# Eight post-norm blocks on one core each: the last block's passage between its FFNs in two halves, transposes tile by tile, and block 1's attention two to four up groups later

## What was changed

- Last block: its passage into FFN 2 is cut into tiles 0 and 1 (`part` 0) and tiles 2 and 3 (`part` 1). The first eight up groups run for 256 columns of `part` 0 and then for those of `part` 1, into eight PSUM banks; the remaining groups of that stage use eight banks too.
- Blocks 2 to 6: `TC` is scaled once, 512 columns wide, two chunks by ScalarE and six by VectorE (before: three and five, in 384 and 128 columns). `normal_c` of tiles 1 and 2 comes one tile step later. Four receptance groups instead of three stand at the passage, and from block 3 on the last key and value groups go to PSUM banks 0 and 3, and the receptance groups start at other banks.
- Blocks 0 and 1: the TensorE transposes go tile by tile, each tile as soon as its `z` is written. Block 1's attention steps lie two to four units later (`PLAN`). In block 0 the first tile is normalized before the last tile's statistics, and the first weight load waits for the second tile of `x`.
- End of the last block: the root of the final layer norm is taken by ScalarE (Ln, Exp) instead of VectorE's Newton steps.

```diff
...
@@ -72,12 +72,12 @@
                     r=[0] * 8, t=[0] * 8, o=[0] * 8, nw=0, zb=0, tb=0, sums=0, fr=[0] * 8,
                     add=[0] * 4, x=0)
     if b == 1:
-        return dict(bn=[0, 1, 2, 3], rs=4, z=[5, 5, 6, 6], tr=7,
-                    mix=[7 + n // 2 for n in range(16)] + [17 + 2 * c for c in range(8)],
-                    k=[16 + 2 * c for c in range(8)], v=[17 + 2 * c for c in range(8)],
-                    r=[32 + c // 4 for c in range(8)], t=[32 + c // 4 for c in range(8)],
-                    o=[34 + i // 2 for i in range(8)], nw=38, zb=38, tb=41, sums=42,
-                    fr=[64 + i + 2 * (i // 4) for i in range(8)], add=[41, 42, 43, 44], x=45)
+        return dict(bn=[2, 3, 5, 7], rs=8, z=[9, 9, 10, 10], tr=11,
+                    mix=[11 + n // 2 for n in range(16)] + [19 + 2 * c for c in range(8)],
+                    k=[18 + 2 * c for c in range(8)], v=[19 + 2 * c for c in range(8)],
+                    r=[34 + c // 4 for c in range(8)], t=[34 + c // 4 for c in range(8)],
+                    o=[36 + i // 2 for i in range(8)], nw=40, zb=40, tb=42, sums=43,
+                    fr=[64 + i + 2 * (i // 4) for i in range(8)], add=[42, 43, 44, 45], x=46)
     base = 128 if b == 2 else 64
     p = dict(k=KU[:7] + [43 if b == 2 else 47], v=[u + 1 for u in KU[:7]] + [44 if b == 2 else 48], o=[base + 12 + 2 * i + i // 4 for i in range(8)],
              nw=base + 28, zb=base + 28, tb=base + 33, sums=base + 34,
@@ -91,8 +91,7 @@
     else:
         p.update(bn=[0, 1, 2, 3], rs=5, z=[6, 6, 7, 7], za=[7, 7, 8, 8], tr=11,
                  mix=[11 + 5 * n // 6 for n in range(24)],
-                 r=[48] * 3 + [64 + 2 * (c - 3) for c in range(3, 8)],
-                 t=[64, 64] + [65 + 2 * (c - 3) if c > 3 else 65 for c in range(2, 8)])
+                 r=[48] * 4 + [67, 69, 71, 72], t=[64, 64, 65, 66, 68, 70, 72, 73])
     return p
 
 
@@ -122,7 +121,8 @@
     return 24 * b + 8 * MIX_ORDER[b].index(s) + c + 1
 
 
-TURN_ACT, TURN_DVE = (0, 1, 2), (4, 5, 6, 3, 7)
+TURN_ACT, TURN_DVE = (0, 1), (4, 5, 6, 2, 3, 7)
+UP_ORDER = (4, 0, 5, 6, 1, 2, 3, 7)
 O_ORDER = [(hf, j) for hf in range(2) for j in range(TT)]
 
 
...
@@ -329,6 +330,12 @@
                 k = 4 + (i % 2 if b == 2 and 20 <= i < 28 else i % 4)
                 if b == 0 and (20 <= i < 24 or 28 <= i < 32):
                     k = i % 4
+                if b >= 3 and 20 <= i < 28:
+                    k = 4 + (i + 2) % 4
+                if b >= 3 and i in (18, 19):
+                    k = 3 * (i - 18)
+                    banks[b, i] = k, (v_d, 8 * (b - 1) + 5 + k)
+                    continue
                 banks[b, i] = k, last.get(k)
                 last[k] = drained(b, i)
                 if b == 2 and i == 19:
@@ -343,6 +350,14 @@
 
         def turned_of(b):
             return TB if b == 0 else TC
+
+        def turned_part(b, part):
+            if b < NB - 1:
+                return d_trC, 64 * (b + 1), 0, 512
+            return (d_trL if part else d_trC), (32 if part else 64 * b + 32), 256 * part, 256
+
+        def up_bank(pos, m):
+            return ps[m % 8 if STAGES[pos] == (NB - 1, 1) else m % 4]
 
 
         def tensor(pe):
@@ -352,15 +367,16 @@
                     pe.wait_ge(prev[0], prev[1])
                 return ps[k]
 
-            def transposes(out, src, cp):
-                v = out[:].bitcast(BF16)
-                for c in range(2):
-                    for j in range(TT):
-                        o = 512 * c + 128 * j
-                        ins = pe.transpose(v[:, o:o + 128],
-                                           src[j][:, 128 * (2 * cp + c):128 * (2 * cp + c + 1)],
-                                           ident[:])
-                return ins
+            def transposes(b, i0, ready, done):
+                outs = [enter(b, i0 + cp)[:].bitcast(BF16) for cp in range(4)]
+                for j in range(TT):
+                    pe.wait_ge(ready, 4 * b + j + 1)
+                    for c in range(KT):
+                        o = 512 * (c % 2) + 128 * j
+                        ins = pe.transpose(outs[c // 2][:, o:o + 128],
+                                           z[j][:, 128 * c:128 * (c + 1)], ident[:])
+                        if j == TT - 1 and c % 2:
+                            ins.then_inc(done, 1)
 
             def receptance(b, c):
                 out = enter(b, 20 + c)
...
@@ -474,27 +484,53 @@
                 b, w = STAGES[pos]
                 tile = weights(pos, m // 2)
                 src = turned_of(b) if w else sums_of(b)
-                if m >= 4:
+                if m >= 8 and (b, w) == (NB - 1, 1):
+                    pe.wait_ge(a_up, 32 * pos + m - 7)
+                elif m >= 4:
                     pe.wait_ge(a_up, 32 * pos + m - 3)
                 elif pos:
                     pb, pw = STAGES[pos - 1]
                     pe.wait_ge(v_acD if pw else v_d, 8 * pb + 4 + m + 1)
-                for i in range(KT):
-                    k = 4 * (i % 2) + i // 2
+                    if w == 1 and b >= 2 and m == 0:
+                        pe.wait_ge(a_ek, 8 * (b + 1) + 8)
+                    if w == 1 and b >= 2 and m == 3:
+                        pe.wait_ge(v_ekm, 8 * (b + 1) + 8)
+                for i, k in enumerate(UP_ORDER):
                     if m == 0 and w == 0 and i == 0:
                         pe.wait_ge(v_TB, 8 * b + 8)
                     if m == 0 and w == 1 and b < 2 and i == 0:
-                        pe.wait_ge(a_evC, 6 * b + 6)
-                        pe.wait_ge(v_evC, 10 * b + 10)
+                        pe.wait_ge(a_evC, 2 * b + 2)
+                        pe.wait_ge(v_evC, 6 * b + 6)
                     if m == 0 and w == 1 and b >= 2:
                         if k in TURN_ACT:
-                            pe.wait_ge(a_evC, 6 * b + 3 + TURN_ACT.index(k) + 1)
+                            pe.wait_ge(a_evC, 2 * b + TURN_ACT.index(k) + 1)
                         else:
-                            pe.wait_ge(v_evC, 10 * b + 5 + TURN_DVE.index(k) + 1)
+                            pe.wait_ge(v_evC, 6 * b + TURN_DVE.index(k) + 1)
                     o = 1024 * (m % 2) + 128 * k
-                    ins = pe.matmul(ps[m % 4][:], tile[:, o:o + 128], src[:, 512 * k:512 * (k + 1)],
+                    ins = pe.matmul(up_bank(pos, m)[:], tile[:, o:o + 128],
+                                    src[:, 512 * k:512 * (k + 1)],
                                     start=(i == 0), stop=(i == KT - 1))
                 ins.then_inc(p_up, 1)
+
+            def up_part(pos, m, part):
+                b = NB - 1
+                tile = weights(pos, m // 2)
+                if part == 0 and m < 4:
+                    pe.wait_ge(v_d, 8 * b + 4 + m + 1)
+                elif part == 0:
+                    pe.wait_ge(a_fr, 8 * b + 8)
+                for i, k in enumerate(UP_ORDER):
+                    if m == 0 and k in TURN_ACT:
+                        pe.wait_ge(a_evC, 2 * b + 2 * part + TURN_ACT.index(k) + 1)
+                    elif m == 0:
+                        pe.wait_ge(v_evC, 6 * b + 6 * part + TURN_DVE.index(k) + 1)
+                    o = 1024 * (m % 2) + 128 * k
+                    c0 = 512 * k + 256 * part
+                    ins = pe.matmul(up_bank(pos, m)[:, 256 * part:256 * (part + 1)],
+                                    tile[:, o:o + 128], turned_of(b)[:, c0:c0 + 256],
+                                    start=(i == 0), stop=(i == KT - 1))
+                if part:
+                    ins.then_inc(p_up, 1)
 
             def down(pos, hf, q, j):
                 b, w = STAGES[pos]
@@ -505,7 +541,7 @@
                     pe.wait_ge(a_up, 32 * pos + 4 * q + 4)
                 if q == 0:
                     if hf == 0:
-                        pe.wait_ge(a_up, 32 * pos + 28 + j + 1)
+                        pe.wait_ge(a_up, 32 * pos + (24 if (b, w) == (NB - 1, 1) else 28) + j + 1)
                     elif w == 0:
                         pe.wait_ge(v_d, 8 * b + j + 1)
                     else:
@@ -537,7 +573,11 @@
             rows = Rows(attention)
             for pos, (b, w) in enumerate(STAGES):
                 rescale = pos == POS[0, 1]
-                for m in range(32):
+                halves = 8 if (b, w) == (NB - 1, 1) else 0
+                for part in range(2):
+                    for m in range(halves):
+                        up_part(pos, m, part)
+                for m in range(halves, 32):
                     up(pos, m)
                     if rescale:
                         scale(m // 2 + 2, 2 * (m % 2))
@@ -706,13 +746,22 @@
                 act.activation(out=rs["C"][:, 0:2, j:j + 1], in_=rs["C"][:, 0:2, j:j + 1],
                                func=AF.Exp, scale=-0.5).then_inc(a_rsC, 1)
 
-            def evict_c(b, last):
-                act.wait_ge(d_trC3 if last else d_trC, 16 * (b + 1) if last else 48 * (b + 1))
-                o, n = (384, 128) if last else (0, 384)
```

(100 more changed lines are left out.)

## The computation

```python
def attn_ref(x):                                   # first half of the layer
    xn = ln(x); xp = shift(xn)                     # shift by one token
    k = (xn * mix_k + xp * (1 - mix_k)) @ Wk       # v, r alike
    r = sigmoid(... @ Wr)
    wkv = scan(a = ew * a + exp(k) * v, b = ew * b + exp(k), out = a / b)
    x = x + r * wkv @ Wo
    yn = ln(x); yp = shift(yn)
    kk = square(relu((0.5 * yn + 0.5 * yp) @ Wfk))   # FFN 1, 1024 -> 4096
    return x + sigmoid(yn @ Wfr) * (kk @ Wfv)        # FFN 1, 4096 -> 1024

def ffn_ref(x):                                    # FFN 2, weights stored as integers with scales
    h = ln(x)
    return x + 0.5 * (silu(h @ w1 + b1) @ w2 + b2)

x = ln(x + attn_ref(x))
x = ln(x + ffn_ref(x))
```

## Baseline

| | |
|---|---|
| time, median of 3 | 2530.82 us (2530.11 to 2542.6) |
| profiled execution: time, span of the slowest core | 2531.29 us, 2529.7 us |
| spans of cores 0 to 7 | 2508.1, 2526.5, 2507.2, 2515.9, 2529.7, 2519.2, 2526.7, 2518.5 us |
| TensorE matmuls busy | 2396.2 us, 95% |
| VectorE, ScalarE, GpSimd busy | 1233.2, 832.7, 204.4 us (49, 33, 8%) |
| up matmuls of FFN 2 (`TC`, line 495), 2048 | 463.7 us busy, 26.3 us idle ahead of them |
| chain that ended last | TensorE 80%, VectorE 8%, DMA 5%, issue 3%, ScalarE 2% |
| granted TensorE clock, mean of the core | 0.982 |

### Its profile

One profiled execution on the slowest core, in us unless ns is written; L12 is line 12 of the kernel. 1 busy time (PEld: TensorE's weight loads), 2 busy tenths in 40 slices (PEclk: granted clock), 3 DMA queues, 4 the chain that ended last, 5 costly groups with the idle time before them and its releaser, 6 DMA issues.

```text
span 2529.7 us, 36982 instructions; the slowest of 8 cores (2507.2 to 2529.7 us)
## 1 busy us (share of the span) xinstructions
PE 2396.2 (95%) x11008; PEld 1078.3 (43%) x11008; DVE 1233.2 (49%) x2270; ACT 832.7 (33%) x1355; POOL 204.4 (8%) x168
## 2 busy tenths in 40 slices
PE   5789999799999999999999999999999999999898
PEld 2344444334444444444444444444444444444343
DVE  5867665576433662345622654336633456223303
ACT  5353153141222524144331624216142343313040
POOL 1210210021010001100011001100011000110010
PEclk9999999899999999999999999999999999999999
DMA  9999768999855654564446645556455655445443
GB/s 171 244 229 215 160 191 192 192 218 223 228 176 193 198 139 164 172 217 167 150 150 192 218 149 167 167 185 200 145 160 173 225 167 154 154 146 191 138 150 121
DMA packets 203720, 454.71 MB, mean 180 GB/s; under 512 B 98128, under 2 KB 98128, under 8 KB 203536
## 3 DMA queue, kind: packets, MB, share of 16 engines
q1 hardware_dynamic: 189136, 399.93, 49.6%
q0 software_dynamic: 14400, 52.44, 13.5%
HBM read 422.94 MB, written 60.82 MB: 191 GB/s over the span
## 4 chain that ended last, share of the span: by engine, by line
PE 80%; DVE 8%; DMA 5%; issue 3%; ACT 2%; SPq 1%; DVEq 0%; POOL 0%; ACTq 0%; POOLq 0%
PE ps L515 31%; PE ps L495 29%; PE ps L440 4%; PE ps L460 4%; PE ps L415 3%; PE ps L422 3%; PE ps L375 3%; DMA x<-xcore 1%; PE ps L533 1%; DMA TC<-z 1%; SPq L1310 1%; DVE bsA L780 1%; DVE bb L945 1%; DVE z L813 1%; ACT um L600 1%
## 5 line engine op out<-in xcount | busy, mean ns | idle before, releaser
L515 PE MATMUL ps<-wF,hid 128*128 128x512 bf16 x4096 | 920.1, 380 | 11.1 <-DMA wF<-wfv 9.2
L515 PEld LDWEIGHTS ps<-wF,hid 128*128 128x128 bf16 x4096 | 400.6, 98 | 499.3 <-issue 20.1
L495 PE MATMUL ps<-TC,wF 128*128 128x512 bf16 x2048 | 463.7, 383 | 26.3 <-ACT TC L714 23.9
L495 PE MATMUL ps<-TB,wF 128*128 128x512 bf16 x2048 | 454.4, 380 | 2.1 <-ACT hid L749 2.0
L495 PEld LDWEIGHTS ps<-TC,wF 128*128 128x128 bf16 x2048 | 201.9, 99 | 274.3 <-issue 40.2
L495 PEld LDWEIGHTS ps<-TB,wF 128*128 128x128 bf16 x2048 | 200.2, 98 | 246.6 <-issue 8.2
L751 ACT ACTIVATE hid<-ps,vec 128x512 bf16<-128x512 f32 x256 | 175.8, 687 | 365.2 <-PE ps L495 364.8
L1061 DVE SCALAR_TENSOR_TENSOR acc<-acc,ps 128x512 f32<-128x512 f32 x64 | 43.7, 687 | 359.5 <-PE ps L515 359.4
L749 ACT ACTIVATE hid<-ps 128x512 bf16<-128x512 f32 x256 | 151.5, 593 | 174.7 <-PE ps L495 173.7
L1215 POOL TENSOR_TENSOR acc<-acc,b2q 128x1024 f32<-128x1024 f32 x32 | 75.3, 2352 | 1406.0 <-ACT acc L720 1406.0
L1115 DVE TENSOR_TENSOR hid<-hid 128x512 bf16<-128x512 bf16 x256 | 107.9, 426 | 96.3 <-ACT hid L749 95.8
(11 more groups left out here) (116 smaller groups left out, 1854.2 us busy)
## 6 DMA issues: line engine op xcount, KB each, us to landing
wF<-s_w SPq DMA_DIRECT2D x224, 512.0 KB, 3.8
wF<-s_fk SPq DMA_DIRECT2D x112, 512.0 KB, 4.9
wF<-s_fv SPq DMA_DIRECT2D x96, 512.0 KB, 3.3
wA<-s_kv SPq DMA_DIRECT2D x56, 512.0 KB, 4.9
x<-xcore SPq DMA_DIRECT2D x32, 512.0 KB, 7.9
wF<-wfv POOLq DMA_DIRECT2D x32, 512.0 KB, 8.2
wF<-q POOLq DMA_DIRECT2D x32, 512.0 KB, 9.3
s_w<-wF SPq DMA_DIRECT2D x32, 512.0 KB, 8.3
```

What stands on the lines that cost most here:

```text
L495: ins = pe.matmul(ps[m % 4][:], tile[:, o:o + 128], src[:, 512 * k:512 * (k + 1)], start=(i == 0), stop=(i == KT - 1))
L515: ins = pe.matmul(ps[j][:], hid[:, 512 * m + 128 * j:512 * m + 128 * (j + 1)], tile[:, 512 * u:512 * (u + 1)], start=(m == 0), stop=(m == 31))
```

## Forecast, written ahead of the run

TensorE was taken as the bound, its matmuls busy for 95% of the span; gains at its idle seams summed to 36 us, less 6 for DMA, 30 us: 2501 us predicted, range 2488 to 2515.

## Measured

The edit saved 1.5% of the run time.

The changed kernel took 2494.88 and 2497.74 us in its two undisturbed executions, against 2530.11 to 2542.6 us of the kernel before on the same chip: a ratio of 0.9849 with a 95% interval of 0.9801 to 0.9896. (Two more executions, of 2812.94 and 2889.31 us, had one or both dies at a lower mean granted TensorE clock, 0.83 to 0.89; they are left out.) Run again on another chip the ratio was 0.9828 (0.9811 to 0.9845). The kernel became about 1.6% faster; 2501 us had been forecast.

A forecast was written before the change was run, and what follows sets the result against it.

The forecast's parts named there:

- Passages of blocks 2 to 6: Five passages: a fourth receptance group fills each and new banks end the `ek` wait; 20.3 us idle to 6, 14 won.
- half-rate term: Matmuls just behind an idle stretch at the passages run at half rate; less idleness gives back another 4 us or so.
- Last passage: Last block: TensorE works on tiles 0 and 1 while 2 and 3 are turned; 4 of 11.1 us left, 7 won.
- End: The Newton chain at the end, 3.25 us, becomes two short ScalarE instructions; 2.5 us won.
- Blocks 0 and 1: First stages: 9 us won at transposes and start, of which 6 may come back as waits for weights.
- The 6 us from block 1's transposes: Block 1: transposes come four up groups later, past their wait of 7.05 us; about 6 us won.
- 1 us for the start and 2 for block 0's second norm: Block 0: transposing tile by tile wins 2 us in the second norm and 1 us at the start.
- The way to the other side: DMA turns queue up, five passages end 3 us later, bank 3's eviction delays; about 2536 us; slower chance 0.02.
- The deduction for DMA: First stages, near their DMA limit: some of 9 us won may return as waits for weights; 6 us taken off.

## Afterwards

### Why the prediction was right

**Main cause.** TensorE was the bound, and the change took idle time from it at a few seams of its own stream. With all of blocks 0 and 1 taken back, so that only the passages between the two FFNs and the end remained changed, the kernel kept a ratio of 0.9895 (0.9877 to 0.9913), 26.7 us of 2538.4; with blocks 0 and 1 changed alone it had 0.9971 (0.9935 to 1.0008), 7.4 us. On the cores that kept a mean granted clock of 0.984 or more the median span fell by 29.4 and by 6.9 us, and by 35.4 us with the whole change. In the profiles on the first chip 28.8 of the 36.4 us between the slowest cores lie at the passages and the end. The passages are the main cause, and the whole was 0.9849 at first and 0.9828 in a repeat.

**Passages of blocks 2 to 6: 14 us of idleness and 4 us of half-rate matmuls forecast.** The stretch that holds them fell from 1747.7 to 1734.4 us at the median and by 17.3 us between the slowest cores. Right, and two edits make it together. With three receptance groups at the passage instead of four the stretch grows by 6.7 us, or by 9.4 to 11.9 us against kernels with four on the same chip. Without the new banks the fourth group waits about 6 us at each passage for a bank that VectorE empties only after it has scaled `TC`, 30.2 us in five waits, and the stretch is 23.6 us longer than in the kernel before. Work meant to fill a wait has to be free of what the wait is for, down to its PSUM bank. The Trainium skill, "Perfetto Trace Analysis", section "Optimization Strategy", says that the same gap coming back on the engine that should be busy can mean too little SBUF or PSUM. The five `ek` waits of the kernel before, 1.5 us in the mean, were such a gap, and three of 0.6 us are left; but the number of banks stayed, and what ended them was another choice of banks. The new way of scaling `TC` and the later normalization of tiles 1 and 2 were not tried alone: with three groups, as before, the waits for `TC` at the five passages were still 5.5 to 10.1 us on the eight cores, against 8.9 to 12.8 us in the kernel before.

The half-rate term held at few passages: behind its `ek` wait the slowest core before took 3.57 us for eight matmuls, at a granted clock of 0.50, the lower of TensorE's two levels (1.2 and 2.4 GHz), at the first two passages, and 1.89 us at 1.00 at the other three. Over the eight cores five of the forty passages had such a group. So about 3.4 us of it, 2 x (3.57 - 1.89), are a part of the slowest core's 17.3 us and hardly any of the median's 13.3.

**Last passage: 7 us forecast, 4 of 11.1 left.** The idle time became 1.83 + 1.73 = 3.6 us, because 64 half-width matmuls (7.79 us) ran while tiles 2 and 3 were normalized and turned. The stretch up to the first up group fell by 8.7 us at the median, the up groups grew by 1.2 us, net 7.5 us: right. The growth is not the price of the half width, whose matmuls start 0.109 us apart, half of 0.216. It is the second wait (1.73 us) and the first eight matmuls of each part, which follow the scaling of `TC` chunk by chunk (1.2 us in both parts), less about 2 us that the granted clock gives back: in the kernel before it was 0.54 from 2407 to 2411.5 us, behind the idle 11 us, near the lower of the two levels; in the changed kernel it was 1.00 from 2371 to 2388 us.

**End: 2.5 us forecast, 3.0 measured** (9.4 to 6.4 us), the root's chain falling from 3.25 to 0.70 us.

**Blocks 0 and 1: 9 us won and 6 given back forecast.** This is the term that was mis-sized, 3 against 7.7 us between the slowest cores and 13.7 at the median, and its parts came out otherwise. The 6 us from block 1's transposes did not come. The wait of 7.05 us, from which they were taken, was that of the slowest core; on the other seven it was 1.6 to 3.1 us. The transposes no longer wait, but the up groups behind them now run out of weights. The changed kernel's core 5:

```profile
149.90 1.95 PE L376 MATMUL ps<-identsb,z 128*128 128x128 bf16 x32
158.56 11.82 PE L510 MATMUL ps<-TB,wF 128*128 128x512 bf16 x42 [6.71 <-DMA wF<-wfk]
```

Between the slowest cores a wait of 7.05 us for `z` was exchanged for one of 6.71 us for weights, as the deduction of 6 us for DMA had it. At the median the waits for weights in this stage grew from 2.1 to 7.2 us, and the stage takes 91.3 us where it took 92.5. (The DMA engines of the kernel before were 90% busy in the fourth fortieth too, not 70% as said above.)

What came instead had not been forecast. Block 1's first receptance group no longer waits for its mix. That group in the kernel before (core 4) and in the changed one (core 5):

```profile
235.67 9.34 PE L375 MATMUL ps<-mr,wA 128*128 128x512 bf16 x32 [4.67 <-DVE mr L847]
...
235.32 7.07 PE L391 MATMUL ps<-mr,wA 128*128 128x512 bf16 x32
```

All eight cores of the kernel before waited 4.7 us there, none of the changed one, and with block 1's plan alone taken back the wait was there again on the four cores that kept their clock. About 2 us more lie in these stretches but belong to the passages: TensorE's wait for VectorE's weight products in the second FFN stage's down matmuls fell from 4.0 to 2.1 us; it was 2.0 us with blocks 0 and 1 taken back and 4.1 us with them changed alone.

The stretch up to the first up group, forecast at 1 us for the start and 2 for block 0's second norm, gave 5.3 us (133.3 to 128.0). At the median the first receptance matmuls come 5.4 us sooner; the second norm won 1.8 us, which the matmuls behind it lost again (on core 5 the granted clock was 0.72 from 112 to 118 us). At the start the 512 KB weight load that had run beside the first tiles of `x` was held back. Core 5, issue of that load and the first matmuls that need the mix, in the kernel before:

```profile
1.55 0.69 POOL L1195 DMA_DIRECT2D wF<-wr  x1 [0.86 <-POOLq L130]
...
28.20 0.38 PE L375 MATMUL ps<-mr,wF 128*128 128x512 bf16 x1 [2.81 <-DVE mr L847]
```

and in the changed kernel:

```profile
9.01 0.69 POOL L1249 DMA_DIRECT2D wF<-wr  x1 [8.32 <-DMA x<-xcore]
10.62 1.29 DVE L831 BATCH_NORM_STATS2 bsA<-x 128x6 f32<-128x512 f32 x2 [0.54 <-DMA x<-xcore]
...
23.32 1.25 PE L391 MATMUL ps<-mr,wF 128*128 128x512 bf16 x2 [4.26 <-DVE mr L898]
```

The third tile's statistics start at 10.62 us instead of 13.83, and the first receptance matmuls at 23.32 instead of 28.20. Whether the held-back load does it was not tried alone; the tile-wise transposes and the earlier first norm take part.

**The way to the other side** (turns of `z` queuing up, the passages 3 us longer, 2536 us) did not happen: tiles 2 and 3 are normalized back to back, yet `TC` is scaled about when the fourth group ends. **The deduction for DMA** was right in kind and fell on one term alone. That the whole came within 7 us of the forecast is in part luck: in blocks 0 and 1, gains that had not been forecast stood in for one that did not come.

**What stays open.** The two parts measured alone give 0.9866 where the whole gave 0.9828 on one chip; the intervals allow both. How much of blocks 0 and 1 reaches the time stays between nothing and 17 us by the interval of the run with them alone; by the traces it is about 7 us on the latest core. The ratios on the third chip hold a share of the granted clock. There eight of nine executions of the kernel before had cores with a mean clock under 0.98, three of eight with blocks 0 and 1 changed alone, and none of four of the changed kernel. The one execution of the kernel before without such cores took 2518.95 us, and the changed kernel 2492.93 to 2497.82, which would be 21 to 26 us; the first two profiles, without such cores, differ by 36.4. Whether the change itself makes the lower clock rarer is not shown: on the second chip every execution of its variants had cores at a mean of 0.98 or less. Also not tried alone: the two halves of the last passage and ScalarE's root, whose gains are read from their own stretches (these kept 65.9 and 9.3 us in the kernel with blocks 0 and 1 changed alone); and the single edits of blocks 0 and 1 other than block 1's plan.

### What to carry to other kernels

Where one engine is the bound, its idle time in the trace, seam by seam, is a price list: add up what each seam's wait is worth and what work can be moved into it, and ask for every piece of filler which buffer it needs and who empties that buffer. Read each wait on all cores before it enters the sum: one of 7.05 us here was 1.6 to 3.1 us on the other seven. In a stretch where loads keep pace only just, a wait taken out ahead of the weights can come back as a wait for weights, as it did here, so count it once. And at the start of a program the order of the first loads is worth a trial of its own; here it was one change among several.

### What the runs showed of the hardware

Not expected: in the profiles of all four kernels on the second chip at least two cores, and in one of them all eight, ran a stretch in the early stages at a granted clock of 0.81, between TensorE's two levels of 1.2 and 2.4 GHz, and then returned to 1.00. On core 0 of the kernel with blocks 0 and 1 taken back it was 0.81 in each window from 130 to 280 us, with TensorE busy 28.9 to 29.8 of 30 us, and 1.00 from 310 to 340 us, with TensorE busy 29.8. With it went about 11 us in the first up stage (103.9 us where the same text took 92.5 at the median). With three receptance groups only cores 0 and 1 had it, and they were the slowest of the eight (2525.1 and 2513.2 us, the fastest 2479.0); the time of a kernel on eight cores then tells of that stretch and not of the edit alone. It seems to come on pairs of cores: in the fourteen executions of the kernel before on the second and third chips the cores with a mean granted clock under 0.98 were always both of a pair (0 and 1, 2 and 3, 4 and 5, 6 and 7), 28 pairs of 56.

The Trainium skill, "TensorE: Matmul & The Clock Gate", section "Seeing it yourself", tells of a peak-current limit that takes a whole die to 13/16 of the clock and holds it while the load lasts. The 0.81 agrees with 13/16; that two cores of a die had it alone, and that it ended while TensorE was as busy as before, does not agree, and here the rows decide.
